# q and k of the later images by split float32r products in a two-layer attention kernel

### Which function is being tuned?

```python
def _L0_conv_ref(x, Wv, Wq, Wk, Wu, bn_gamma, bn_beta):
    ...
    xf = x.reshape(B, C, N)
    v = jnp.einsum('oc,bcn->bno', Wv, xf)
    q = jnp.einsum('ic,bcn->bni', Wq, xf)
    k = jnp.einsum('ic,bcn->bin', Wk, xf)
    relation = jnp.einsum('bni,bim->bnm', q, k) / dist
    relation = jax.nn.softmax(relation, axis=-1)
    y = jnp.einsum('bnm,bmo->bno', relation, v)
    y = y.transpose(0, 2, 1).reshape(B, C, H, W)
    u = jnp.einsum('oc,bchw->bohw', Wu, y)
    mean = jnp.mean(u, axis=(0, 2, 3), keepdims=True)
    var = jnp.var(u, axis=(0, 2, 3), keepdims=True)
    u_hat = (u - mean) * jax.lax.rsqrt(var + BN_EPS)
    u_bn = u_hat * bn_gamma[None, :, None, None] + bn_beta[None, :, None, None]
    return jax.nn.relu(u_bn + x)
...
def _L1_conv_ref(x, gn_w, gn_b, qkv_w, qkv_b, proj_w, proj_b):
    ...
    h = _group_norm(x, gn_w, gn_b).reshape(B, C, H * W)
    qkv = jnp.einsum('oc,bcn->bon', qkv_w, h) + qkv_b[None, :, None]
    q, k, v = jnp.split(qkv, 3, axis=1)
    attn = jax.nn.softmax(jnp.einsum('bcn,bcm->bnm', q, k) * scale, axis=-1)
    h = jnp.einsum('bcm,bnm->bcn', v, attn)
    h = jnp.einsum('oc,bcn->bon', proj_w, h) + proj_b[None, :, None]
    return x + h.reshape(B, C, H, W)
```

### Which lines change?

Three products on high and low parts replace the plain f32 product from image 3 on. ScalarE copies the high part of a half of x into a buffer, GpSimd subtracts it from x for the low part; both use the second half of two tiles that are otherwise idle in this stage. The weights are split once. The second half of an image is projected in step 8(b-1)+3 in place of 8(b-1)+1, which moves the takes of k and q, the doubling of k, the load of x and the Gram products. A buffer of the second block takes the place of one of the first.

```diff
@@ -43,6 +43,7 @@
 WARM_LAYER = 4
 Z_SLOTS = 10
 SLOTS = (3, 2)
+SPLIT_X = 3
 
 
 GRAM_COLS = 2 + C + 2
@@ -72,12 +73,14 @@
     return [key for key, step in table.items() if step == g]
 
 
-QK = {(b, h): qk_step(b) + h for b in range(1, B) for h in range(2)}
+QK = {(b, h): qk_step(b) + (h if b < SPLIT_X else 3 * h) for b in range(1, B) for h in range(2)}
 QK_TAKEN = {key: step + 1 for key, step in QK.items()}
-QK_LO_TAKEN = {key: step + (1 if key == (1, 1) else 2) for key, step in QK.items()}
-K_DOUBLED = {b: qk_step(b) + (2 if b == 1 else 3) for b in range(1, B)}
-
-X_LOAD = {(b, h): (5, 6)[h] if b == 2 else NT * (b - 2) + 1 + h for b in range(2, B) for h in range(2)}
+QK_LO_TAKEN = {key: step + (1 if key == (1, 1) or key[0] >= SPLIT_X and key[1] else 2) for key, step in QK.items()}
+K_DOUBLED = {b: qk_step(b) + (2 if b == 1 else 3 if b < SPLIT_X else 4) for b in range(1, B)}
+X_SPLIT = {(b, h): NT * (b - 1) + (-2, 1)[h] for b in range(SPLIT_X, B) for h in range(2)}
+X_LO_TAKEN = {(b, h): NT * (b - 1) + (-1, 1)[h] for b in range(SPLIT_X, B) for h in range(2)}
+
+X_LOAD = {(b, h): (5, 6)[h] if b == 2 else NT * (b - 2) + (1 + h if b <= SPLIT_X else 3 * h) for b in range(2, B) for h in range(2)}
 V_SHIFT = {(b, p): NT * (b - 1) + (5 if b == 1 else 3) + p
            for b in range(1, B) for p in range(NT // 2)}
 V_SPLIT = {(0, 2): 0, (0, 3): 1}
@@ -88,7 +91,7 @@
 W0_FOLD = 2
 
 LOAD_W1 = NT * (B - 1) + 3
-GRAM = {(b, i): NT * (b + 1) + 4 + i for b in range(OWN) for i in range(NT // 2)}
+GRAM = {(b, i): NT * (b + 1) + (4 + i if b + 2 < SPLIT_X else (5, 6, 7, 7)[i]) for b in range(OWN) for i in range(NT // 2)}
 GRAM_ADDED = {b: NT * (b + 2) - 1 for b in range(OWN)}
 
 
@@ -144,9 +147,10 @@
         z_mean = sb("z_mean", [P, KC])
         gram_w = sb("gram_w", [P, KC, C])
         u = sb("u", [P, KC, N])
-        ut = sb("ut", [P, 2, C])
 
         wqk_raw = sb("wqk_raw", [P, KC, P])
+        wqk_hi = sb("wqk_hi", [P, KC, P], F32R)
+        wqk_lo = sb("wqk_lo", [P, KC, P], F32R)
         w0_whole = sb("w0_whole", [P, KC, C])
         w0_hi = sb("w0_hi", [P, KC, C], F32R)
         w0_lo = sb("w0_lo", [P, KC, C], F32R)
@@ -188,6 +192,7 @@
         u_flat = u[:, :, :].rearrange("p k n -> p (k n)")
         wv_raw, wu_t = (u_flat[:, i * KC * C:(i + 1) * KC * C].rearrange("p (k c) -> p k c", c=C)
                         for i in range(2))
+        ut = gram_w
         qkv_raw, wp_t = tok[:, 0:3 * KC, :], tok[:, 3 * KC:4 * KC, :]
 
         z_turned = v[:, (OWN + 1) % 2, :, :].rearrange("p t c -> p (t c)")\
@@ -203,6 +208,8 @@
         k_hi_done, k_lo_done, k0_hi_twice, k0_lo_twice, k_twice, q_hi_done, q_lo_done = (
             sem(s) for s in ("k_hi_done", "k_lo_done", "k0_hi_twice", "k0_lo_twice", "k_twice",
                              "q_hi_done", "q_lo_done"))
+        wqk_hi_done, wqk_lo_done, x_hi_done, x_lo_pool = (
+            sem(s) for s in ("wqk_hi_done", "wqk_lo_done", "x_hi_done", "x_lo_pool"))
         mean_set, shift_ps, shift_ready, tok_shifted, v_hi_done, v_lo_done = (
             sem(s) for s in ("mean_set", "shift_ps", "shift_ready", "tok_shifted", "v_hi_done",
                              "v_lo_done"))
@@ -246,6 +253,7 @@
 
             return a_ps[:, (1, 0, 1)[f], :].rearrange("p (k c) -> p k c", c=C)
 
+        x_hi, x_lo = (a[:, 1, :].rearrange("p (k n) -> p k n", k=KC) for a in (in_hi, in_lo))
         pt_hi = (pt_hi_own[:, 0, :, :], pt_hi_own[:, 1, :, :],
                  in_hi[:, 0, :].rearrange("p (a c) -> p a c", c=P))
         pt_lo = (pt_lo_own[:, 0, :, :], pt_lo_own[:, 1, :, :],
@@ -325,7 +333,10 @@
 
             def load_x(b, h):
 
-                sp.wait_ge(qk_proj, 2 * (b - 1) + h + 1)
+                if b <= SPLIT_X:
+                    sp.wait_ge(qk_proj, 2 * (b - 1) + h + 1)
+                else:
+                    sp.wait_ge(x_lo_pool, 2 * (b - 1 - SPLIT_X) + h + 1)
                 sp.dma_start(x_raw[:, h, :, :].rearrange("p k n -> p (k n)"), x[b, h])\
                     .then_inc(x_loaded[h], 16)
 
@@ -384,9 +395,16 @@
                 if b >= 1:
                     pe.wait_ge(q_lo_done, 2 * b + h - 1)
                 pe.wait_ge(x_loaded[h], 16 * (b + 1))
+                if b >= SPLIT_X:
+                    pe.wait_ge(wqk_lo_done, 1)
+                    pe.wait_ge(x_lo_pool, 2 * (b - SPLIT_X) + h + 1)
                 for k in range(KC):
-                    last = mm(m_ps[:, h, :], wqk_raw[:, k, :], x_raw[:, h, k, :],
-                              k == 0, k == KC - 1)
+                    if b < SPLIT_X:
+                        last = mm(m_ps[:, h, :], wqk_raw[:, k, :], x_raw[:, h, k, :],
+                                  k == 0, k == KC - 1)
+                    else:
+                        last = mm3(m_ps[:, h, :], wqk_hi[:, k, :], wqk_lo[:, k, :],
+                                   x_hi[:, k, :], x_lo[:, k, :], k == 0, k == KC - 1)
                 last.then_inc(qk_proj, 1)
 
             def scores_0(n):
@@ -689,6 +707,12 @@
             def copy(o, i):
                 return nc.scalar.activation(o, i, ACT.Copy)
 
+            def split_x(b, h):
+                act.wait_ge(x_loaded[h], 16 * (b + 1))
+                if b > SPLIT_X or h > 0:
+                    act.wait_ge(qk_proj, 2 * b + h)
+                copy(x_hi[:, :, :], x_raw[:, h, :, :]).then_inc(x_hi_done, 1)
+
             def take_k(b, h):
                 act.wait_ge(qk_proj, 2 * b + h + 1)
                 copy(kt[INTER:P, 2 * (b % 2), half(h)], m_ps[INTER:P, h, :]).then_inc(k_hi_done, 1)
@@ -785,6 +809,10 @@
                 for b, h in at_step(QK_TAKEN, g):
                     take_k(b, h)
                     take_q(b, h)
+                for b, h in at_step(X_SPLIT, g):
+                    split_x(b, h)
+                if g == NT:
+                    copy(wqk_hi[:, :, :], wqk_raw[:, :, :]).then_inc(wqk_hi_done, 1)
                 for b, pair in at_step(V_SPLIT, g):
                     split_v(b, pair)
                 if g == 1:
@@ -981,6 +1009,9 @@
                     turn_blocks(0, g - 1)
                 if g == W0_FOLD + 1:
                     split_fold(0)
+                if g == NT + 4:
+                    dve.wait_ge(wqk_hi_done, 1)
+                    less_hi(wqk_lo[:, :, :], wqk_raw[:, :, :], wqk_hi[:, :, :]).then_inc(wqk_lo_done, 1)
                 for b in at_step(GRAM_ADDED, g):
                     add_gram(b)
                 for b, h in at_step(QK_LO_TAKEN, g):
@@ -1188,6 +1219,11 @@
             for g in range(TILES + H_LAG):
                 if g >= H_LAG:
                     take_lo(0, g - H_LAG)
+                for b, h in at_step(X_LO_TAKEN, g):
+                    pool.wait_ge(x_hi_done, 2 * (b - SPLIT_X) + h + 1)
+                    nc.gpsimd.tensor_tensor(x_lo[:, :, :], x_raw[:, h, :, :],
+                                            x_hi[:, :, :].bitcast(F32), ALU.subtract)\
+                        .then_inc(x_lo_pool, 1)
                 for b, pair in at_step(V_LO_TAKEN, g):
                     split_v_lo(b, pair)
                 for b, pair in at_step(V_SHIFT, g):
```

### What does the profiler show before the change?

The page is one execution under the profiler, slowest core; times in us unless marked ns, Lnnn a source line. Parts: engine busy times, 40 slices in busy tenths (PEclk is TensorE's granted clock), DMA queues, the critical chain, the costliest instruction groups (busy, mean ns, idle before and its releaser), DMA issues.

```text
span 412.8 us, 7366 instructions; the slowest of 8 cores (408.3 to 412.8 us)
## 1 busy us (share of the span) xinstructions
PE 394.0 (95%) x2660; PEld 354.0 (86%) x2660; DVE 328.0 (79%) x532; ACT 269.9 (65%) x454; POOL 247.3 (60%) x143
## 2 busy tenths in 40 slices
PE   6679899999999999999999999999999999999996
PEld 5348689988997999899889979999998987888996
DVE  0599799898988998798889988969966258687853
ACT  1676787787688769767886877677855335434651
POOL 0655699796688778767968786678746210011430
PEclk9998999999999999999999999999999999999999
DMA  7948869756964886497569746746684000024542
GB/s 152 322 106 232 233 149 279 188 125 201 207 178 105 245 227 136 104 269 198 122 160 235 194 102 155 200 108 142 133 237 103 0 2 0 2 52 103 118 112 76
DMA packets 49907, 62.03 MB, mean 150 GB/s; under 512 B 5520, under 2 KB 45072, under 8 KB 49424
## 3 DMA queue, kind: packets, MB, share of 16 engines
q1 hardware_dynamic: 49296, 61.04, 57.9%
q10 hardware_dynamic: 576, 0.52, 0.4%
HBM read 19.60 MB, written 1.05 MB: 50 GB/s over the span
## 4 chain that ended last, share of the span: by engine, by line
PE 60%; DVE 18%; DMA 9%; issue 5%; ACT 4%; SPq 3%; POOL 0%; DVEq 0%; ACTq 0%
PE a_ps L373 32%; PE m_ps L373 14%; PE s_ps L373 13%; DVE turned L910 7%; DMA pt<-turned 6%; DVE pexp L889 4%; SPq L280 3%; DMA x_raw<-x_dram 3%; ACT pexp L740 1%; DVE neg_max L1113 1%; PE s_ps L508 1%; DVE kt L876 1%; DVE qs L876 1%; DVE z L926 1%; ACT pexp L818 1%
## 5 line engine op out<-in xcount | busy, mean ns | idle before, releaser
L1178 POOL TENSOR_TENSOR pt_lo<-pt,pt_hi 128x1024 fp32r<-128x1024 f32 (+2 forms) x50 | 114.8, 2296 | 92.3 <-ACT pt_hi L690 92.2
L910 DVE STREAM_TRANSPOSE turned<-pexp 128x1024 f32<-128x1024 f32 x71 | 147.3, 2075 | 3.7 <-ACT pexp L818 3.7
L373 PE MATMUL a_ps<-v,pt_hi 128*128 128x256 f32 x752 | 139.0, 285 | 3.4 <-POOL pt_lo L1178 1.9
L373 PEld LDWEIGHTS a_ps<-v,pt_hi 128*128 128x128 f32 x752 | 119.4, 192 | 7.5 <-POOL pt_lo L1178 2.9
L373 PE MATMUL a_ps<-v,pt_lo 128*128 128x256 f32 x376 | 106.8, 284 | 0.0
L740 ACT ACTIVATE pexp<-pexp,neg_max 128x1024 f32<-128x1024 f32 x64 | 73.6, 1150 | 35.7 <-DVE neg_max L894 35.3
L889 DVE CUSTOM_DVE_ANT_0 pexp<-s_ps,fixed 128x1024 f32<-128x1024 f32 x64 | 77.8, 1216 | 15.0 <-PE s_ps L373 15.0
L373 PE MATMUL s_ps<-kt,qs 128*128 128x512 f32 x256 | 76.6, 420 | 4.4 <-issue 1.9
L690 ACT ACTIVATE pt_hi<-pt 128x1024 fp32r<-128x1024 f32 (+4 forms) x57 | 53.3, 947 | 34.0 <-DMA pt<-turned 32.7
L373 PEld LDWEIGHTS a_ps<-v,pt_lo 128*128 128x128 f32 x376 | 72.4, 193 | 0.0
L1178 POOL TENSOR_TENSOR in_lo<-pt,in_hi 128x1024 fp32r<-128x1024 f32 x21 | 50.5, 2405 | 22.2 <-ACT in_hi L690 22.0
(11 more groups left out here) (130 smaller groups left out, 466.7 us busy)
## 6 DMA issues: line engine op xcount, KB each, us to landing
pt<-turned SPq DMA_DIRECT2D x280, 128.0 KB, 2.7
x_raw<-x_dram SPq DMA_DIRECT2D x16, 512.0 KB, 5.7
tok<-x_tok_dram SPq DMA_DIRECT2D x15, 512.0 KB, 6.8
kt<-kt SPq DMA_DIRECT2D x7, 512.0 KB, 4.8
tok<-qkv_w_dram SPq DMA_DIRECT2D x1, 768.0 KB, 5.7
out_dram<-u SPq DMA_DIRECT2D x3, 256.0 KB, 2.2
fixed<-consts_dram SPq DMA_DIRECT2D x1, 576.0 KB, 10.0
fixed<-consts_dram SPq DMA_DIRECT2D x1, 512.0 KB, 11.8
```

The source lines that it names most:

```text
L373: return nc.tensor.matmul(o, a, b, start=start, stop=stop)
L910: nc.vector.transpose(turned_32[:, slot, :, :, :].rearrange("p q a c -> p a q c"), pexp[:, n % 2, :].rearrange("p (a r q) -> p a q r", a=N ...
L1178: nc.gpsimd.tensor_tensor(by_quadrants(pt_lo, layer, n, part), by_chunks(layer, n, part), by_quadrants(pt_hi, layer, n, part).bitcast(F32) ...
```

### What were the times without the change?

| | |
|---|---|
| time, median of three runs | 416.8 us (414.72 to 431.56) |
| profiled execution, its own time | 414.58 us |
| its span, slowest core | 412.8 us (cores 408.3 to 412.8) |
| TensorE matmul busy | 394.0 us, 95% |
| VectorE busy | 328.0 us, 79% |
| ScalarE busy | 269.9 us, 65% |
| GpSimd busy | 247.3 us, 60% |
| granted TensorE clock of the cores | 0.987 to 0.999 |

### Faster or slower?

The edit cost 1.3% of the run time.

The changed kernel took 421.5 us (median of four runs, 419.17 to 423.99) where the kernel before took 416.52 us: a ratio of 1.0134, with a 95% interval of 1.0099 to 1.0169. It is slower by 1.3%. The profiled execution took 423.99 us; its slowest core, core 3, has a span of 422.2 us.

A forecast was written before the change was run, and what follows sets the result against it. TensorE was taken to bound the kernel where the change acts: executions of 414.6 to 416.8 us minus 3.2 give 411.4 to 413.6, with 0.3 left for small new waits; predicted 412.8 us, range 410.5 to 416.0.

The forecast's parts named there:

- this reserve: GpSimd works on a tile two steps before TensorE wants it, idling 1 us on average before those subtractions; expected to hold.
- the strongest way to the other side: GpSimd's longer bursts or ScalarE's copies reach TensorE: 1 us wait at each of ten bursts, 422 us; no separate chance.
- The saving of the products: TensorE's q and k projections, images 3 to 7: 1.40 us for 1.72 per half-image, saving 3.2 us in all.
- the moved Gram products and takes of q and k: Second half at step 3, not 1: spreads ScalarE and VectorE work more evenly; four Gram products in one step add none.

### Why was the prediction wrong?

The prediction was 412.8 us (410.5 to 416.0), and 421.5 us were measured.

- **The main cause** is a wait that the change built in. TensorE projects the first half of an image at the end of a step, and needs the low part of x that GpSimd makes just before, behind the low part of a tile of weights. In the kernel before that tile's low part was done only 0.9 to 3.1 us ahead of the projection; the new subtraction takes 2.4 us and ScalarE's new copy 1.05 us. The changed kernel waited 3.0 to 10.6 us a core there, 10.6 us on the slowest, and slower products behind the waits added 5 us more on that core. With copy and subtraction one step earlier and nothing else changed, the kernel took 411.0 us, ratio 0.9896 to the kernel before where the change has 1.0134, and the wait was gone on all eight cores.
- **The step that failed**: the prediction said that GpSimd works on a tile two steps before TensorE wants it, and that this reserve would hold for the new work. That is the lead of the weights' low parts over the products that use them. The new low part has another user with another deadline, one step nearer. Its lead had to be read between the end of the instruction ahead of it in GpSimd's order and the start of the projection, and the timelines of the kernel before would have shown 0.9 to 3.1 us over its cores of reserve for 2.4 us of work. The prediction did name the strongest way to the other side: GpSimd's bursts reach TensorE for 1 us at each of ten half-images, 422 us. That this is near the 421.5 measured is luck. At most five half-images waited, never a second half, by up to 3.6 us each, and a part of the loss was the clock; the figure rested on no reading of that place, and the range ended at 416.
- **The moved loads were not costed at all.** They put half of x, half of the tokens and the doubling of k, 512 KB each, within 3.7 us of one another, with a tile's quadrants between them; these landed 8.5 us after their issue on core 3, where the median is 2.7. With the loads of x put back alone the kernel took 413.4 us and the waits of images 4 to 7 for the low part of x were gone. The Trainium skill, page "DMA: Bandwidth & Descriptors", section "Queues, rings and completion order", says that each DMA engine takes a ring's descriptors in the order in which they stand. The trace agrees: the quadrants behind the two loads were the late ones. Neither loads nor order is the cause alone: image 3 has the new order and the old loads, and waited 0.65 to 1.8 us a core; with the earlier low part the bunched loads cost no wait for the low part of x at all. With both edits the kernel took 412.8 us, no better than with the earlier low part alone.
- **The clock added to it, and the prediction had no term for that.** On the slowest core the granted clock was 0.54, near 1.2 GHz, in the 6 us behind a wait of 3.55 us, which cost 2.7 us in slower products, and 0.72 behind one of 2.28 us, which cost 1.8. Not each wait did this: behind one of 3.07 us on the same core it stayed at 1.00.
- **The sum on that core closes.** From VectorE's transposition of the eleventh tile of weights to that of the fifty-third, a stretch that holds all ten changed half-images, it took 209.8 us, against 194.1 on the slowest core with the low part one step earlier: 15.7 us more. The waits are 10.6 of these, the slower products at the low clock 4.5, and about 0.25 us behind each of the three other waits makes 0.7. On four other cores the stretch was about as long as before or shorter (197.9 to 199.6 us, against 199.3 to 199.5), but the time is that of the slowest core.
- **The saving of the products was right in mechanism and size**: 1.40 us a half-image where they don't follow a wait, against 1.72 us, 3.2 us for ten. The stretch from the eleventh tile to the fifty-third takes 194.1 to 194.2 us with the earlier low part on the four cores where TensorE is never idle from 85 to 300 us, and 197.0 to 197.4 us on the eight cores with all of the new work but plain products, 2.8 to 3.3 us more. The times alone don't show it (411.0 against 411.8 us, within the spread of both).
- **A gain was missed.** The prediction said that the moved Gram products and takes of q and k add nothing. They removed up to 2.2 us, a small wait for VectorE in each of five images. With all the new work running but plain products the kernel took 411.8 us against 415.5 us. The stretch from the eleventh tile to the fifty-third is 2.1 to 2.4 us shorter there, which is this gain; the rest of the 3.6 us lies outside of it and stays open, and the interval reaches down to 2.4 us.

So a change that saved 3.2 us of products and up to 2.2 us of waits lost more than it brought to a wait, and to the slower clock behind it, on the slowest cores. Why cores 2, 3 and 6 waited twice as long as the others in the profiled execution was not settled; in the other runs other cores were the slowest.

### What carries over to other kernels?

When work is put into the fixed order of an engine that has idle time, read the reserve for that very place: the end of the instruction ahead of it against the start of its own consumer, on the trace of the kernel before, and not the lead of the engine's other results. If it is no larger than the new work, move the work a step earlier; that cost nothing here and was worth 2.3% (0.9896 against 1.0134). And when loads move, look at what else is issued in the same microseconds: a small transfer that others wait for pays for the large ones ahead of it.

### What did the runs show of the hardware that was not expected?

- The quadrants of a tile, 128 KB an issue, land in 2.7 us as a median and took 8.5 us behind two loads of 512 KB on the same queue.
- A wait on TensorE costs more than itself also at full clock: behind one of 0.20 us a group of eight products took 1.20 us in place of 0.96, and behind one of 3.07 us a group of six took 1.65 in place of 1.40.
- The granted clock was 0.54 in the 6 us behind an idle time of 3.55 us and 0.72 behind one of 2.28 us, and stayed at 1.00 behind one of 3.07 us on the same core: the length of the wait alone did not decide it.
